# First attention maxima computed inside the token stage of the second batch

## The edit

The first superslot's 128 banks move from the prelude into the token stage's groups 8 to 15, two banks in each of the 64 slots, right behind the gate and up products. Their rows are loaded into new tiles, in the space of the expert weights' raw tiles, with the rows of every second key group in partitions 64 to 111. The two misc banks become one tile of 1024 columns, and VectorE reduces both in one instruction, before it adds the expert before. The projections wait until the pair has been read. The prelude keeps the 16 banks of the second superslot, and the loads of the first head's rows are issued in another order and half of them earlier.

```diff
+        with ExitStack() as lent:
+            raw_own = [lent.enter_context(nc.sbuf_tensor(f"raw{i}", [P, 2, KC, FI], F32)) for i in range(4)]
+        keys0, queries0 = sb("keys0", [P, S // 2], F32R), sb("queries0", [P, QH], F32R)
...
-        misc = [pb(f"misc{i}", [P, 512], F32) for i in range(2)]
+        both = pb("misc", [P, 2 * 512], F32)
+        misc = [both[:, i * 512:(i + 1) * 512] for i in range(2)]
...
+        def pairs_before(g, e):
+            return max(0, (g - GPB) * E + e)
...
+            def rows_for_pairs():
+                for grp in range(2):
+                    for term in range(3):
+                        rows = slice(64 * grp + HD * term, 64 * grp + HD * (term + 1))
+                        sp.dma_start(keys0[rows, :].bitcast(F32).rearrange("r (n t) -> r n t", t=GT),
+                                     c.parts_d[1, ORDER[1][term], 0:HD, :].rearrange("r (n g t) -> r g n t", g=2, t=GT)[:, grp, :, :]).then_inc(pairs_in, DMA)
+                        sp.dma_start(queries0[rows, :].bitcast(F32), c.parts_d[0, ORDER[0][term], 0:HD, 0:QH]).then_inc(pairs_in, DMA)
...
+                if g == GPB - 1:
+                    for i in range(2):
+                        sp.wait_ge(parts_stored[i], (SPLITS // 2 * GPB + 1) * DMA)
+                    for m in range(PAIRS - 4, PAIRS):
+                        split_ready(sp, m)
+                    rows_for_pairs()
                 if last:
                     for i in range(2):
                         sp.wait_ge(parts_stored[i], (SPLITS // 2 * NG + 1) * DMA)
+                    sp.wait_ge(gu_full, (NG * E - E // 2) * KC)
+                    first_head(nc, c, (0, 1))
                     sp.wait_ge(gu_full, NG * E * KC)
-                    first_head(nc, c, (0, 1))
+                    first_head(nc, c, (2, 3))
...
+            def score_pair(g, e):
+                idx = pairs_before(g, e)
+                t, pair = divmod(idx, BANKS // 2)
+                if idx == 0:
+                    pe.wait_ge(pairs_in, 2 * 2 * 3 * DMA)
+                pe.wait_ge(misc_free, min(NG, g + 1) * len(MISC) + (sum(len(u) for at, u in MISC_AFTER.items() if at < e) if g < NG - 1 else 0))
+                if idx:
+                    pe.wait_ge(pair_read, idx)
+                for grp in range(2):
+                    r0 = 64 * grp
+                    nc.tensor.matmul(misc[grp], queries0[r0:r0 + TERMS, t * P:(t + 1) * P], keys0[r0:r0 + TERMS, pair * GT:(pair + 1) * GT],
+                                     start=True, stop=True).then_inc(pair_full, 1)
...
             def misc_unit(g, par, n, first):
                 kind, i = MISC[n]
+                if g > GPB:
+                    pe.wait_ge(pair_read, pairs_before(g - 1, next(e for e, u in MISC_AFTER.items() if n in u) + 1))
...
                     gate_up(g, par, e)
+                    if g >= GPB:
+                        score_pair(g, e)
...
+            def pair_maximum(g, e):
+                idx = pairs_before(g, e)
+                t, pair = divmod(idx, BANKS // 2)
+                dve.wait_ge(pair_full, 2 * (idx + 1))
+                nc.vector.reduce_max(c.first_maxima[:, t, pair:pair + 1], both[:, :], AX.X).then_inc(pair_read, 1)
...
                         nc.vector.tensor_tensor(hraw[half][:, :], gated[half][:, :], up[half][:, :], ALU.mult).then_inc(hid_ready, 1)
+                    if g >= GPB:
+                        pair_maximum(g, e)
                     if e:
                         add_expert(g, par, e - 1)
...
-        WHEN_IN = {0: (0, 1), QT * RINGB: (2,), QT * BANKS: (3,)}
+        WHEN_IN = {0: (1, 3), RINGB: (2,)}
...
             sp.sem_inc(sums_stored, DMA)
-            first_head(nc, c, (2, 3))
...
-            for g in range((QT + AHEAD) * BANKS):
+            for g in range(AHEAD * BANKS):
                 for part_n in WHEN_IN.get(g, ()):
                     pe.wait_ge(c.first_in[part_n], 2 * 3 * DMA)
-                t, b = first_order(g)
-                max_bank(g, t, b, 0, g // (QT * BANKS), g % 2)
+                max_bank(g, g // BANKS, g % BANKS, 0, 1, g % 2)
+            pe.wait_ge(c.first_in[0], 2 * 3 * DMA)
...
-            for half in range(2):
-                for t in range(QT):
-                    for i in range(3 * half, 3 * half + 3):
-                        maximum((half * QT + t) * RINGB - half * RINGB, t, i, 0)
             negated(0, 0)
```

More of the change, by code:

```diff
@@ L130, in token_phase @@
         v_sb = [sb(f"v_sb{i}", [P, 2, D], F32) for i in range(2)]
-        raw_own = [sb(f"raw{i}", [P, 2, KC, FI], F32) for i in range(4)]
+        with ExitStack() as lent:
+            raw_own = [lent.enter_context(nc.sbuf_tensor(f"raw{i}", [P, 2, KC, FI], F32)) for i in range(4)]
+        keys0, queries0 = sb("keys0", [P, S // 2], F32R), sb("queries0", [P, QH], F32R)
         wr, bq, temp = sb("wr", [P, KC, E], F32), sb("bq", [P, KC], F32), sb("temp", [P, 1], F32)
@@ L186, in token_phase @@
         vchain = sem("vector_chain")
+        pairs_in = sem("first_head_for_maxima_in")
+        pair_full = sem("score_pair_full")
+        pair_read = sem("score_pair_read")
         passed = sem("passed")
@@ L790, in rows_of @@
             return dram[g * GT:(g + 1) * GT, :].rearrange("(t p) d -> p t d", p=P)
[L792 to L797, removed]
         @block.sync
@@ L922, in score @@
                 if final and x == STB:
-                    pe.wait_ge(sc_read, reductions(SUPERS * QT * BANKS - 1))
+                    pe.wait_ge(sc_read, reductions((SUPERS - 1) * QT * BANKS - 1))
                 if final and x >= WIDE:
@@ L981, in body @@
                             if not (last and to >= 2 * heads):
-                                max_bank(((s + 1) * QT + t) * BANKS + i, t % QT, i, to // 2 % RING, to % 2, 1)
+                                max_bank((s * QT + t) * BANKS + i, t % QT, i, to // 2 % RING, to % 2, 1)
                             if i == 2:
@@ L1044, in negated @@
             def negated(s, par):
-                dve.wait_ge(sc_read, reductions((s + 1) * QT * BANKS - 1))
-                nc.vector.tensor_reduce(nm[:, :], mx[par][:, :, :], AX.X, ALU.max, negate=True).then_inc(max_chain, 1)
+                if s:
+                    dve.wait_ge(sc_read, reductions(s * QT * BANKS - 1))
+                nc.vector.tensor_reduce(nm[:, :], (mx[par] if s else c.first_maxima)[:, :, :], AX.X, ALU.max, negate=True).then_inc(max_chain, 1)
             def high_part(s):
@@ L1079, in _ @@
                 for i in range(MAXIMA):
-                    maximum((QT + t) * BANKS, t, i, 1)
+                    maximum(t * BANKS, t, i, 1)
             def body(h0, heads, at):
@@ L1090, in body @@
                             if to < SUPERS:
-                                maximum(((s + 1) * QT + t) * BANKS, t % QT, i, to % 2)
+                                maximum((s * QT + t) * BANKS, t % QT, i, to % 2)
                             if t == QT and s + 1 < SUPERS:
@@ L1238, in layer @@
             c.before = sb("before", [P, E, E], F32)
+            c.first_maxima = sb("first_maxima", [P, QT, BANKS // 2], F32)
             c.bk, c.bqs = (sb(n, [P, KC], F32) for n in ("bk", "bqs"))
```

## The program it belongs to

```python
xn = layernorm(x)                                   # x: (2, 4096, 256), float32
q, k, v = (xn @ W.T + b for each of Wq, Wk, Wv)     # 16 heads of 16; q * 16 ** -0.5
probs = softmax(q @ k.T)                            # per batch and head: 4096 x 4096
attn  = (probs @ v) @ Wo.T + bo
w     = routing_weights(sigmoid(xn @ Wr / temperature))   # 8 experts
ffn   = sum over e of w[e] * ((silu(xn @ Wg[e]) * (xn @ Wu[e])) @ Wd[e])
out   = x + attn + ffn
```

## The kernel as it stood

| what | value |
|---|---|
| median of three runs | 6256.24 us (6254.44 to 6256.65) |
| profiled execution, time and span | 6257.91 us, span 6256.2 us |
| TensorE matmul busy | 6164.1 us (99%) |
| VectorE busy | 5534.3 us (88%) |
| ScalarE busy | 4839.5 us (77%) |
| score maxima, VectorE, whole kernel | 4783.2 us in 6144 reductions |

### Profiler output for the unedited kernel

How to read it: one execution, slowest core, us unless ns; L and a number is a source line. 1 busy time by engine, 2 the same in 40 slices (tenths; PEclk the granted TensorE clock), 3 DMA queues, 4 the chain that set the end, 5 groups by cost and what they waited for, 6 DMA issues and landing times. The chain is left out here.

```text
span 6256.2 us, 120429 instructions
## 1 busy us (share of the span) xinstructions
PE 6164.1 (99%) x48392; PEld 3144.9 (50%) x48392; DVE 5534.3 (88%) x8291; ACT 4839.5 (77%) x9075; POOL 524.3 (8%) x540
## 2 busy tenths in 40 slices
PE   8999999989999999999999999999999999999998
PEld 7888888844444444444444444444444444444444
DVE  5555555479999999999999999999999999999993
ACT  4333333319888898888888888888889888888896
POOL 3222222200000000000000000000000000000000
PEclk9999999969999999999999999999999999999999
DMA  3111111121111111111111111111111111111113
GB/s 100 48 48 49 49 48 48 39 32 29 34 34 34 35 32 30 30 31 30 31 31 30 31 30 31 30 31 30 30 30 31 36 33 33 34 35 36 32 50 129
DMA packets 243448, 244.68 MB, mean 39 GB/s; under 512 B 159616, under 2 KB 204416, under 8 KB 236544
## 3 DMA queue, kind: packets, MB, share of 16 engines
q1 hardware_dynamic: 231864, 206.04, 15.1%
q0 software_dynamic: 11024, 30.94, 2.1%
HBM read 159.26 MB, written 76.58 MB: 38 GB/s over the span
## 5 line engine op out<-in xcount | busy, mean ns | idle before, releaser
L1042 DVE TENSOR_REDUCE mx<-sc 128x1 f32<-128x512 f32 (+1 forms) x6144 | 4783.2, 846 | 13.8 <-PE sc L915 13.5
L1022 ACT ACTIVATE pr<-st 128x512 f32<-128x512 f32 x8120 | 4266.3, 603 | 483.7 <-PE st L928 480.1
L915 PE MATMUL sc<-experts 48*128 48x512 f32 x8192 | 2825.9, 446 | 22.6 <-DVE mx L1042 13.8
L928 PE MATMUL st<-experts 50*128 50x512 f32 x8120 | 2699.1, 432 | 0.1
L936 PE MATMUL pv<-pr,vst 128*32 128x256 f32 (+1 forms) x24440 | 2398.8, 464 | 2.1 <-ACT pr L1022 0.9
L928 PEld LDWEIGHTS st<-experts 50*128 50x128 f32 x8120 | 1308.1, 184 | 1828.9 <-ACT pr L1022 1654.5
L915 PEld LDWEIGHTS sc<-experts 48*128 48x128 f32 x8192 | 1330.1, 186 | 92.6 <-DVE mx L1042 75.0
L936 PEld LDWEIGHTS pv<-pr,vst 128*32 128x32 f32 x24440 | 481.8, 108 | 958.2 <-issue 915.6
L449 ACT ACTIVATE gated<-gate 128x512 f32<-128x512 f32 x256 | 152.2, 599 | 565.9 <-PE up L75 565.5
L671 DVE TENSOR_TENSOR hraw<-gated,up 128x512 f32<-128x512 f32 x256 | 174.5, 686 | 415.3 <-ACT gated L449 403.0
L75 PE MATMUL down<-experts,hid 128*128 128x256 f32 x3072 | 390.1, 283 | 15.0 <-POOL hid L499 15.0
(11 more groups left out here) (111 smaller groups left out, 1298.6 us busy)
## 6 DMA issues: line engine op xcount, KB each, us to landing
experts<-parts_d SPq DMA_DIRECT2D x372, 256.0 KB, 4.3
parts_d<-part SPq DMA_DIRECT2D x64, 512.0 KB, 2.8
x_in<-in_L_attn_hidden_states SPq DMA_DIRECT2D x16, 512.0 KB, 4.7
v_d<-v_sb SPq DMA_DIRECT2D x32, 256.0 KB, 2.1
vst<-v_d SPq DMA_DIRECT2D x128, 64.0 KB, 2.2
sums_d<-oT SPq DMA_DIRECT2D x256, 32.0 KB
whole<-sums_d POOLq DMA_DIRECT2D x32, 256.0 KB, 3.0
recs<-rden_d POOLq DMA_DIRECT2D x32, 256.0 KB, 5.5
```

The lines of the kernel that those rows point to most:

```text
L915: nc.tensor.matmul(sc_bank(g % RINGB), qr[par][r0:r0 + TERMS, q0:q0 + P], kr[par][r0:r0 + TERMS, b * GT:(b + 1) * GT], start=True, stop=Tr ...
L928: nc.tensor.matmul(score_bank(at, x), kr[par][r0:r0 + ROWSM, kb * P:(kb + 1) * P], qr[par][r0:r0 + ROWSM, q0:q0 + GT], start=True, stop=Tr ...
L1022: nc.scalar.activation(pr[:, (QSUB * kb + j) % PRING, :], score_bank(2 * at + q, x), ACT.Exp).then_inc(st_read, 1)
L1042: nc.vector.reduce_max(mx[par][:, t, i:i + 1], sc_bank(first, n), AX.X).then_inc(sc_read, 1)
```

## Expected

TensorE was taken to pace the second batch's token groups and VectorE the prelude. From 6256 us, minus 74.6 for the prelude, plus 23, 9 and 3 in the token stage, it predicted 6217 us, range 6200 to 6238.

## Timing with the edit

Faster: a run takes 0.62% less time than it did.

The changed kernel takes 6217.23 us (median of four runs, 6216.51 to 6219.22) against 6256.44 us (6254.44 to 6257.73): 39.2 us less, a ratio of 0.9938 with a 95% interval of 0.9925 to 0.9951. The profiled execution's span is 6215.9 us against 6256.2 us.

A forecast was written before the change was run, and what follows sets the result against it.

The forecast's parts named there:

- The prelude's pace: Attention stage's prelude: VectorE paces four score banks every 2.33 us; removing 128 of 144 banks takes 74.6 us off the critical path.
- The wait ahead of the prelude: Before the 16 banks that stay: the head's rows must still land; half asked for earlier, wait taken as unchanged.
- The pair's price: Token stage, TensorE: 128 added score matmuls, 0.23 us each; 29 us one after another, 15 us overlapped, taken as 23.
- The transposes held up in the second slot: Token stage's second slot: VectorE already late, so transposes into shared banks come about 1.3 us late in seven groups, 9 us.
- The first pair's wait for its rows: Token stage, second batch: the first pair of score matmuls may wait some 3 us for its rows.
- The way to a slower kernel: Token stage: VectorE reads each pair late, TensorE loses another 1.16 us in 64 slots, about 6288 us; slower given 0.03.

## Looking back

### Why the prediction was right, and which of its terms were not

The main cause is that the first superslot's 128 score banks left a stretch where nothing overlaps them and went where TensorE alone sets the pace. Ahead of the superslots VectorE needed 2.33 us for every four banks while TensorE waited for it (its granted clock was 0.50 there); that stretch fell from 83.5 to 9.7 us, 73.8 us less. In the token stage, where TensorE is busy 99.6% of the time, the same work cost 34.5 us. The difference, with 1 us from the superslots, is the 40.3 us between the spans; between the medians it is 39.2 us. With the matmuls left out of the token stage the kernel took 6188.7 us, 28.5 us less. By the ends of the token stage in the two traces (1300.2 and 1325.7 us) they cost 25.5 us net of the wait for VectorE that they hide; the rest of the 28.5 lies in the superslots, whose instructions that edit leaves as they are.

**The prelude's pace (74.6 us forecast, 73.8 measured): right.** It was bound by one engine at an even pace, so banks times pace was enough.

**The wait ahead of the prelude, taken as a wait for the head's rows and as unchanged: the size was right, the wait another one, and it is owed to a part of the change.** The prelude starts 8.8 us after the last down product, before and after, and both traces put that to TensorE's own sequencer and not to the rows. Before, half of the rows were fetched behind the prelude's first banks; the shorter prelude has no room for that. With all of them asked for after the last gate and up product, the rows did come last: the prelude started 19.7 us after the last down product, 10.9 us more, and the kernel took 6226.1 us.

**The pair's price, 23 us (0.23 to 0.46 us a slot): mis-sized.** It measured 0.62 us a slot, 39 us in 64 slots, of which 0.6 us in each group (0.94 to 0.34 us ahead of the last down product) went into a wait for GpSimd that was there anyway: some 34.7 us net. The forecast asked whether the two matmuls overlap. They do: one alone left the slot at 8.96 us. What it left out is the change from operands of 128 rows to operands of 48 rows and back. With operands of 128 rows in the pair's place the gaps before and behind vanished and the slot grew by 0.45 us, which is two matmuls at the pace of the others; a second 48-row pair next to the first added only 0.24 us. The Trainium skill says so in "TensorEngine Tiling (Array Packing)", Key Properties: changing the tiling mode, and not just the tile, drains TensorE. This trace agrees, with gaps of 0.35 us ahead of the pair and 0.24 us behind it, in which TensorE waits for nothing that the profile shows; that they are a drain is not shown by it.

**The transposes held up in the second slot, 9 us: the mechanism was right, adding it was the mistake.** With the pair's matmuls left out, the transposes waited 1.4 us for the reduction in each group. In the changed kernel they wait some 0.2 us, 1.3 us in seven groups, because the two pairs ahead of them hold TensorE back by 2 x 0.62 = 1.2 us, and VectorE catches up in that time. The two delays run side by side on two engines, so the longer one counts, not their sum. VectorE also got some time back: its normalisation, 806 ns an instruction before, took 615 ns in the changed kernel (why is not shown by a run).

**The first pair's wait for its rows, 3 us: too high.** It was 0.3 us (0.68 us idle ahead of it, where the others have 0.35).

So the forecast of 23 + 9 + 3 = 35 us for the token stage stands against 34.7 + 1.3 + 0.3 = 36.3 us measured. That the sum fits is luck: an underpriced pair and a double count cancelled, and only the runs that changed one part at a time tell them apart. The direction and the bulk of the gain, from the prelude, were no luck.

**The way to a slower kernel**, VectorE reading the pair late in every slot, did not come about, but it is near: with each pair reduced twice the kernel took 6248.9 us, 31.6 us more, although VectorE is then still busy only 66% of that stage (249.2 of 380 us). Its idle time lies in other places than behind the pair: all three kinds of projections waited for it there, which cost 4.4 us a group.

### What to carry to other kernels

Work that stands alone ahead of a stage can be worth moving into a stage bound by another engine; price it there by that engine's time, not by its time where it stood (73.8 us there, 34.5 us here). Matmuls of 48 rows put singly between those of 128 rows paid for the change of shape each time here, so it may pay to put more of them side by side: the second pair cost 0.24 us where the first cost 0.62. That second pair wrote the same banks again; fewer and larger sets in banks of their own were not run. When a change delays two engines ahead of the same meeting point, take the longer delay, and look at what is left of the shorter one before giving it more work.

### What the runs showed of the hardware that was not expected

A single 48-row matmul of 512 columns among 128-row ones cost 0.62 us of TensorE's time, more than two of 128 rows (0.45 us), and the second one beside it in the other row group nothing. The Trainium skill, "TensorE: Matmul & The Clock Gate", The mechanism, has matmuls in different row groups overlap; the run with one of the two left out agrees.

VectorE's normalisation of one tile took 806, 615 and 468 ns on average, in the kernel before, after, and with the reduction doubled, while it slid away from GpSimd's additions on the same tokens. Before, the four instructions start 0.15 us behind GpSimd's (1154.58 and 1154.43), after 1.2 us (1098.61 and 1097.43), with the reduction doubled 2.3 us (1121.34 and 1119.04). Groups of instructions between 700 and 1280 us, kernel before:

```profile
L533 DVE TENSOR_SCALAR xn<-x_in,mv,rstd 128x256 f32<-128x256 f32 x24 | 17.9, 806 | 0.2
```

And kernel after:

```profile
L577 DVE TENSOR_SCALAR xn<-x_in,mv,rstd 128x256 f32<-128x256 f32 x24 | 13.3, 615 | 0.2
```

That the overlap is the cause is argued from these times alone, and not shown: no run took GpSimd's additions away.
